# Queries and keys of attention asked for two units sooner, the first two ordered behind the projections' copies

### What does this kernel compute?

```python
h = patches @ W.T + b                                  # [64, 36, 256]
x = layernorm(h)
Q = x @ wq + bq;  K = x @ wk + bk;  V = x @ wv + bv
Q, K, V = (t.reshape(B * 16, 36, 16) for t in (Q, K, V))
attn = softmax(Q @ K.T / 4)
ctx = (attn @ V).reshape(B, 36, 256)
h = h + affine_layernorm(ctx @ wo + bo + x)
h = h + experts(layernorm(h))                          # top-9 tokens of each of 8 experts
```

### What does the change do?

Queries and keys of units 2 and 3 are now asked for in the embedding's last unit and just ahead of its last store; unit 4's at the start of attention, and those of unit `i + 4` at the end of SyncE's part of unit `i`. ScalarE orders unit 0 at the end of the embedding's unit 9, and unit 1 in unit 10 behind the copy of normed tokens. GpSimd blocks three quarters of unit 0's keys together at the start of unit 10, not two in unit 9 and one in unit 10.

```diff
--- before.py
+++ after.py
@@ -211,6 +211,13 @@
                 r0 = s % 3 * N
                 sp.dma_start(vb[par][r0:r0 + N, s // 3, :, s % 3, 0:HD], src).then_inc(s_v_in[par], 16)
 
+        def next_queries_keys(sp, i, par):
+
+            sp.wait_ge(s_Kc, i - 1)
+            sp.wait_ge(s_Qc, i - 1)
+            stored_for(sp, i, s_qkst, 64)
+            load_qk(sp, i, par)
+
         def order_keys(eng, copy, i, par, uses):
 
             eng.wait_ge(s_q_in[par], uses * 2 * 16)
@@ -343,6 +350,8 @@
                         sp.wait_ge(s_one, 2)
                         stored_for(sp, a, s_vst, 16)
                         load_v(sp, a, a)
+                    if last_unit(i):
+                        next_queries_keys(sp, 2, 0)
                     store_projected(sp, i - 1, 1 - par)
 
                 over_units(sp, body)
@@ -363,11 +372,9 @@
                 pool.wait_ge(s_bias, 9 * 16)
 
                 def body(i, par, uses):
-                    if isinstance(i, int) and i == NU - 2:
+                    if last_unit(i):
                         pool.wait_ge(s_Kc, 1)
-                        block_keys(Kbd0, 0, (0, 1))
-                    if last_unit(i):
-                        block_keys(Kbd0, 0, (2,))
+                        block_keys(Kbd0, 0, (0, 1, 2))
                     pool.wait_ge(s_hve, i + 1)
                     nc.gpsimd.tensor_tensor(rs[:], ve[:], nh[:], ALU.pow).then_inc(s_hrs, 1)
                     nc.gpsimd.tensor_tensor(hb[:, bass.ds(i * 2, 2), :], hs[:], two(be_bc), ALU.add).then_inc(s_hb, 1)
@@ -485,14 +492,16 @@
                     lag = not (isinstance(i, int) and i == 0)
                     if lag:
                         copy_normed(i - 1)
+                    if last_unit(i):
+                        order_keys(act, copy, 1, 1, 1)
+                        order_queries(act, copy, 1, 1, 1)
                     if not last_unit(i):
                         patches(i + 1)
                     if lag:
                         queries_keys(i - 1, 1 - par, uses - 2 + par)
-                    if isinstance(i, int) and NU - 3 <= i < NU - 1:
-                        a = i - (NU - 3)
-                        order_keys(act, copy, a, a, 1)
-                        order_queries(act, copy, a, a, 1)
+                    if isinstance(i, int) and i == NU - 2:
+                        order_keys(act, copy, 0, 0, 1)
+                        order_queries(act, copy, 0, 0, 1)
 
                 patches(0)
                 act.wait_ge(s_wts, 3 * 16)
@@ -619,15 +628,12 @@
             ctx.close()
 
             def sync(sp):
+                next_queries_keys(sp, 3, 1)
                 store_projected(sp, NU - 1, (NU - 1) % 2)
 
                 def body(i, par, uses):
-                    if not (isinstance(i, int) and i >= AU - 2):
-                        sp.wait_ge(s_Kc, i + 1)
-                        sp.wait_ge(s_Qc, i + 1)
-                        stored_for(sp, i + 2, s_qkst, 64)
-                        load_qk(sp, i + 2, par)
                     if isinstance(i, int) and i == 0:
+                        next_queries_keys(sp, 4, 0)
                         return
                     if not (isinstance(i, int) and i == AU - 1):
                         sp.wait_ge(s_PV, i * AQ)
@@ -638,6 +644,8 @@
                         load_contexts(sp, 2 * (i - AU + 2))
                         load_contexts(sp, 2 * (i - AU + 2) + 1)
                     store_contexts(sp, cs, i - 1)
+                    if not (isinstance(i, int) and i >= AU - 4):
+                        next_queries_keys(sp, i + 4, par)
                 over_units(sp, body, AU)
 
             def gpsimd(pool):
```

### What does the profiler show before the change?

One profiled execution on the slowest core, in us unless ns is written; L12 is line 12 of the kernel. 1 busy time (PEld: TensorE's weight loads), 2 busy tenths in 40 slices (PEclk: granted clock), 3 DMA queues, 4 the chain that ended last, 5 costly groups with the idle time before them and its releaser, 6 DMA issues.

```text
span 547.9 us, 12129 instructions
## 1 busy us (share of the span) xinstructions
PE 502.4 (92%) x4367; PEld 455.9 (83%) x4367; DVE 400.8 (73%) x917; ACT 258.9 (47%) x557; POOL 254.0 (46%) x220
## 2 busy tenths in 40 slices
PE   2789999978969988999978999999999999999996
PEld 2689999978746655678866899999999999999996
DVE  2488888867647877599985886859595959586475
ACT  2533454444356866435535662526362534434164
POOL 3324324335937988023333654454646464645012
PEclk9989999997989999999968999999999999999999
DMA  7406756876867777894000205423323232220014
GB/s 204 153 33 124 123 123 128 135 167 74 95 113 101 101 102 94 107 159 154 1 2 0 78 1 121 160 78 97 99 77 99 77 99 77 99 77 23 1 49 125
DMA packets 135580, 51.08 MB, mean 93 GB/s; under 512 B 111999, under 2 KB 129011, under 8 KB 135539
## 3 DMA queue, kind: packets, MB, share of 16 engines
q1 hardware_dynamic: 135539, 50.53, 42.9%
HBM read 38.41 MB, written 12.13 MB: 92 GB/s over the span
## 4 chain that ended last, share of the span: by engine, by line
PE 57%; DVE 15%; SPq 11%; DMA 9%; ACT 4%; issue 4%; POOL 0%; DVEq 0%; ACTq 0%
PE bank L1421 19%; PE bank L1406 15%; PE bank L435 5%; SPq L212 5%; DMA xraw<-in_x 4%; PE bank L1274 3%; PE bank L423 3%; DMA kst<-k_scratch 3%; SPq L268 2%; PE bank L414 2%; DVE pT_lo L520 2%; SPq L205 2%; PE bank L1580 2%; DVE hb L1024 2%; PE bank L1593 1%
## 5 line engine op out<-in xcount | busy, mean ns | idle before, releaser
L1406 PE MATMUL bank<-xin_hi,w_hi 128*128 128x324 f32 (+1 forms) x256 | 76.3, 298 | 0.9 <-ACT hidden L1446 0.9
L234 POOL TENSOR_TENSOR Kbd<-mk,Kc 128x1152 f32<-128x1152 f32 x32 | 67.5, 2139 | 20.9 <-ACT Kc L715 17.2
L1421 PE MATMUL bank<-hidden_lo,w_hi 128*128 128x324 f32 (+1 forms) x256 | 76.6, 299 | 0.0
L1421 PE MATMUL bank<-hidden_hi,w_lo 128*128 128x324 f32 (+1 forms) x256 | 76.1, 297 | 0.0
L1421 PE MATMUL bank<-hidden_hi,w_hi 128*128 128x324 f32 (+1 forms) x256 | 76.0, 297 | 0.0
L1406 PE MATMUL bank<-xin_hi,w_lo 128*128 128x324 f32 (+1 forms) x256 | 75.7, 296 | 0.0
L1406 PE MATMUL bank<-xin_lo,w_hi 128*128 128x324 f32 (+1 forms) x256 | 75.6, 295 | 0.0
L1446 ACT ACTIVATE hidden<-bank 128x252 f32<-128x252 f32 (+1 forms) x128 | 52.6, 411 | 47.3 <-DVE hidden_lo L1510 30.3
L1461 POOL TENSOR_TENSOR w_lo<-w2s,w_hi 128x256 fp32r<-128x256 f32 x64 | 56.3, 896 | 39.1 <-ACT w_hi L1442 39.0
L1510 DVE TENSOR_TENSOR hidden_lo<-hidden,hidden_hi 128x252 fp32r<-128x252 f32 (+1 forms) x128 | 74.1, 579 | 0.0
L1455 POOL TENSOR_TENSOR w_lo<-w1s,w_hi 128x512 fp32r<-128x512 f32 x28 | 44.9, 1635 | 51.9 <-ACT w_hi L1433 51.9
(11 more groups left out here) (162 smaller groups left out, 1282.0 us busy)
## 6 DMA issues: line engine op xcount, KB each, us to landing
w1s<-in_L_ffn_w SPq DMA_DIRECT2D x8, 1024.0 KB, 4.8
w2s<-in_L_ffn_w SPq DMA_DIRECT2D x8, 1024.0 KB, 5.5
xraw<-in_x SPq DMA_DIRECT2D x30, 216.0 KB
v_scratch<-vs SPq DMA_DIRECT2D x11, 216.0 KB
q_scratch<-qs SPq DMA_DIRECT2D x22, 108.0 KB, 4.1
k_scratch<-ks SPq DMA_DIRECT2D x22, 108.0 KB, 5.6
cN<-c_scratch SPq DMA_DIRECT2D x11, 216.0 KB
pb<-p_by_expert SPq DMA_DIRECT2D x8, 297.0 KB, 3.2
```

The costliest lines, as they stand in the source:

```text
L234: nc.gpsimd.tensor_tensor(Kbd[:, 4 * q:4 * q + 4], mask, kg[:, 4 * q:4 * q + 4, :].unsqueeze(2).to_broadcast([P, 4, AB, N]), ALU.mult).the ...
L1406: last = nc.tensor.matmul(bank[i % 4][:, 0:HS[n]], w1p[a][:, k, m * P:(m + 1) * P], xp[b][:, k, OFF[n]:OFF[n] + HS[n]], start=(k == 0 and ...
L1421: last = nc.tensor.matmul(bank[4 + 2 * n + f][:, 0:HS[n]], w2p[a][:, m, f * P:(f + 1) * P], hp[b][:, m, OFF[n]:OFF[n] + HS[n]], start=(m = ...
```

### How fast was the old version?

| what | us or share |
|---|---|
| median of three runs | 552.83 (552.57 to 555.3) |
| the profiled execution's own time | 549.79 |
| its span | 547.9 |
| TensorE busy | 502.4 (92%) |
| VectorE busy | 400.8 (73%) |
| ScalarE busy | 258.9 (47%) |
| GpSimd busy | 254.0 (46%) |
| chain of waits: TensorE | 57% |
| chain of waits: VectorE | 15% |
| chain of waits: SyncE's issuing of transfers | 11% |
| chain of waits: transfers | 9% |

### What did the forecast say?

The order in which transfers are asked for and awaited was taken as the limit, no single engine. From 552.8 us, 4.5 us (embedding) and 7.0 us (attention) came off: 541.3 us, 8 times in 10 between 537 and 546.5.

### Did it help?

New time over old: 0.9878, so faster.

The median went from 553.29 us (550.37 to 556.84, 11 runs) to 547.75 us (543.34 to 555.53, 11 runs). The ratio to the kernel before is 0.9878, with a 95% interval of 0.9847 to 0.9908, that is 5.1 to 8.5 us less. The forecast was 541.3 us, with a range of 537 to 546.5.

The account below looks back on a forecast made before the run.

Parts of the forecast that it names:

- the sign: Whole kernel: faster than before, given a chance of 0.89; within half a per cent 0.06, slower 0.05.
- 4.5 us left from the embedding's end: Embedding's last units: 5.2 us gained at TensorE's next projection, less 0.7 us for GpSimd's blocking of keys, leaves 4.5 us.
- The first term: Embedding's last units, TensorE's projection: its whole 2.33 us idle time plus 2.9 us for the clock, 5.2 us gained.
- The second term: Embedding's last unit: GpSimd blocking three quarters of keys in one go ahead of the normalization costs 0.7 us.
- 7.0 us of the 8.0 us of waits kept in attention: Attention, ScalarE: waits for keys of units 2, 6 and 7 vanish, 8.0 us, of which 7.0 us stay gained.
- the price of late values: Attention: SyncE issues nearly without a pause, so values come late now and then; 7.0 of 8.0 us kept.
- The other side: Later stores and values on SyncE's queue at every unit, plus a 6 us GpSimd hold: near 557 us; slower 0.05.

### Why the forecast had the sign and missed the size

**The main cause of the measured gain is the earlier asking for queries and keys.** With the loads alone moved, the kernel took 0.9839 of the time before (0.9788 to 0.9889); with only the ordering and blocking of units 0 and 1 moved (the new order) it took 1.0002 (0.9971 to 1.0033). In the trace ScalarE's three waits for keys in attention (4.42, 1.73 and 1.82 us) are gone, and attention is 4.7 us shorter. It took 78.8 to 79.8 us in the three profiled kernels with the old loads and 74.2 to 75.5 us in the six profiles with the early ones. That mechanism was forecast. The 6.7 us measured over all executions is more than the 4.7 us of one pair of profiles; the other 2 us are not traced. The untouched routing stage alone took 80.3 to 85.7 us from profile to profile, at different granted clocks.

**Wrong: 4.5 us left from the embedding's end.** The forecast was 5.2 us gained at the projection, less 0.7 us for GpSimd's blocking. The first term came out in the pair of profiles: from the copy of unit 7's keys to that of unit 8's the trace went from 16.7 to 11.7 us (10.7 to 13.4 us in the other profiles with the new order; 14.9 us in the one other profile with the old order). Its reading of the clock was loose: the granted 0.58 was the mean of 7 us in which matrix products followed each other every 0.21 us until about 129.2 us and every 0.11 us after that, so the lower level did not hold throughout; the 2.9 us worked out from the mean do not change by it. The second term was mis-sized: from unit 8's to unit 10's keys it went from 16.9 to 21.7 us, a loss of 4.8 us where 0.7 us had been taken off. Three quarters of keys occupy GpSimd for 6.3 us in one piece, and the power that the last normalization needs stands behind them. TensorE idled 2.5 us for it, and the scores and the start of the projection that followed ran at a granted clock of 0.68, 1.00 before. (With the new order alone the clock stayed at 1.00 behind the same wait, in its one profile.) The runs show that GpSimd's quarters are the cause of the wait. With two and four ahead of the normalization TensorE waited 0.5 and 4.6 us; with three it waited 2.5 us in three profiles and 1.3 us in a fourth. In the time the third quarter shows without the early loads: with only ordering and blocking moved, the kernel took 0.9926 of the time before with two quarters ahead (0.9898 to 0.9953) and 1.0002 with three. Beside the early loads two in place of three gained nothing that the times can show (0.986 and 0.9863), and four cost (0.9932).

**Wrong: 7.0 us of the 8.0 us of waits kept in attention.** It was 4.7 us. The waits themselves were sized well: TensorE's wait for the softmax's copies behind the keys fell from 7.7 to 0.2 us. The step that failed is the price of late values. The forecast named them and took 1.0 us for them; TensorE waited 4.5 us for values in the changed kernel (0.8 us before) and 5.8 us in a second profile of it. The forecast also took SyncE to be relieved by the one pair of loads, about 2.3 us, that leaves its busy stretch. With the remaining three pairs asked for by ScalarE instead, the wait was still 4.9 us in the profiled execution: a store of contexts makes the next issue on SyncE's queue wait about 2.3 us, whichever that is. The Trainium skill, "DMA: Bandwidth & Descriptors", section "Issuing engines are not separate DMA queues", says that starting transfers from several engines saves only the issuing engine's own time, as all run on the same DMA engines. The trace agrees in that the wait for values did not shrink.

**The other side**, slower by repeated late stores and a full hold of 6 us at GpSimd, did not come. The hold was real, but cost about what the new order had gained there, not more.

**Open:** the two gains don't add up. The loads alone give 0.9839 and the new order with two quarters ahead 0.9926, which together would be about 0.977; the kernel with both took 0.986 (0.9825 to 0.9895). In the trace of that kernel values were late by 4.3 us in all, one wait of it 3.3 us. That they take back an earlier start of attention fits it, but no run isolated it. Nor is it known why the loads alone gained 8.9 us by the ratio (6.1 to 11.7), where attention in their trace is 4.3 us shorter.

### What carries over to other kernels?

When a block of work is moved on an engine off the critical path, look for the short operation that stands behind it in program order: here a 0.7 us power on GpSimd decided when TensorE got its last tokens, and with the loads unmoved one block of 2.1 us more ahead of it was the difference between 0.9926 and 1.0002 of the time. Before you count a wait as a gain, ask which wait comes next on that path: when the keys came in time, TensorE waited for the values instead (4.5 us, 0.8 us before). Run each part of a two-part change alone; here the earlier loads were all of the gain and hid that the new order gave nothing.

### What was not expected of the hardware?

VectorE's operation of two elements per partition ahead of the power (`ve`) took 0.17 us in the other units, but 1.18, 3.27 and 5.38 us in the last unit with two, three and four blocks of keys (quarters of a unit's keys) on GpSimd. Each time it ended as GpSimd's blocks ended (133.16 beside 133.13 us with two, 137.55 beside 137.52 us with three, 138.86 beside 138.83 us with four), while VectorE's additions and statistics just before ran beside the same blocks at their usual length. So GpSimd held up VectorE itself. The Trainium skill, "SBUF — State Buffer", section "Who interferes with whom", says that `tensor_scalar` in a two-port mode and GpSimd share a pair of ports, and that the one that comes second is blocked for the other's whole instruction. The trace agrees with the blocking, but shows it lasting over several of GpSimd's back-to-back instructions of 2.1 us: 3.27 us with three quarters, 5.38 us with four. Whether `ve` ran in such a mode the traces do not show.

On SyncE's queue the time of an issue depends on what was issued before it: a load of queries took 2.31 us behind a store of contexts and the next load 0.43 us; without them the first load of values took 2.31 us in place of 0.32 us.
